# Clipping of two quantized linear layers moved from VectorE to GpSimd in a four-block kernel

**Trace summary.** How to read it: one execution, slowest core, us unless ns; L and a number is a source line. 1 busy time by engine, 2 the same in 40 slices (tenths; PEclk the granted TensorE clock), 3 DMA queues, 4 the chain that set the end, 5 groups by cost and what they waited for, 6 DMA issues and landing times.

```text
span 1236.4 us, 12066 instructions
## 1 busy us (share of the span) xinstructions
PE 902.8 (73%) x3972; PEld 496.1 (40%) x3972; DVE 880.7 (71%) x1118; ACT 655.1 (53%) x938; POOL 760.5 (62%) x631
## 2 busy tenths in 40 slices
PE   5323338886948688987958588997858588999488
PEld 3112216362334335563334235564334335555243
DVE  6788987778378977569377987669387987667311
ACT  2566448465636436755636445856637345846120
POOL 1258879785353768986262778987071778997000
PEclk9657558898878589998778588998888588999779
DMA  7303010000000004200000002300000001200000
GB/s 211 136 1 136 1 51 1 1 1 0 34 1 1 1 0 140 82 1 1 34 1 1 0 1 98 125 1 1 34 1 1 0 1 63 109 1 1 0 1 34
DMA packets 25640, 40.29 MB, mean 33 GB/s; under 512 B 7062, under 2 KB 9658, under 8 KB 25067
## 3 DMA queue, kind: packets, MB, share of 16 engines
q1 hardware_dynamic: 25578, 39.54, 9.2%
HBM read 35.34 MB, written 4.19 MB: 32 GB/s over the span
## 4 chain that ended last, share of the span: by engine, by line
PE 33%; DVE 22%; issue 16%; ACT 14%; POOL 13%; SPq 0%; DMA 0%; DVEq 0%; POOLq 0%; ACTq 0%
PE main L934 11%; PE main L749 7%; POOL ring L430 6%; POOL y L455 5%; DVE ring L1167 5%; PE main L697 4%; PE main L987 3%; DVE ring L1161 3%; PE main L765 3%; ACT fq L681 2%; PE main L772 2%; PE main L779 2%; ACT dA L582 2%; ACT L582 1%; ACT L681 1%
## 5 line engine op out<-in xcount | busy, mean ns | idle before, releaser
L455 POOL TENSOR_TENSOR y<-y,ring 128x512 f32<-128x512 f32 x256 | 332.1, 1299 | 158.9 <-ACT y L570 85.8
L1167 DVE TENSOR_TENSOR_SCAN ring<-dA,ring 128x512 f32<-128x512 f32 x256 | 311.0, 1216 | 66.3 <-ACT dA L582 63.6
L430 POOL TENSOR_TENSOR ring<-du,Bs 128x512 f32<-128x512 f32 x256 | 333.8, 1306 | 1.0 <-ACT Bs L577 1.0
L582 ACT ACTIVATE dA<-delta,A_c 128x512 f32<-128x512 f32 x256 | 173.9, 688 | 188.6 <-DVE ring L1167 187.9
L934 PE MATMUL main<-late,fq 128*128 128x512 f32 x512 | 229.4, 606 | 0.0
L1161 DVE TENSOR_TENSOR ring<-ring,bcC 128x512 f32<-128x512 f32 x256 | 169.3, 663 | 54.4 <-PE bcC L799 54.4
L749 PE MATMUL main<-hb,w_hl 128*128 128x256 f16 x1536 | 177.3, 275 | 18.4 <-ACT fq L681 14.9
L749 PEld LDWEIGHTS main<-hb,w_hl 128*128 128x128 f16 x1536 | 150.1, 99 | 49.1 <-ACT fq L681 18.3
L934 PEld LDWEIGHTS main<-late,fq 128*128 128x128 f32 x512 | 100.1, 195 | 119.3 <-issue 117.3
L437 POOL TENSOR_TENSOR ring<-ring,du 128x512 f32<-128x512 f32 x16 | 23.3, 1458 | 125.2 <-ACT ring L561 125.2
L987 PE MATMUL main<-UT,late 128*128 128x512 f32 x128 | 65.1, 657 | 10.9 <-DVE x L1331 9.6
(11 more groups left out here) (232 smaller groups left out, 1301.6 us busy)
## 6 DMA issues: line engine op xcount, KB each, us to landing
late<-in_L_ffn_w_dram SPq DMA_DIRECT2D x5, 4096.0 KB, 14.1
x<-in_x_dram SPq DMA_DIRECT2D x4, 1024.0 KB, 6.5
fq<-in_fside_BxS2xS_dram SPq DMA_DIRECT2D x4, 1024.0 KB, 5.2
out_dram<-x SPq DMA_DIRECT2D x4, 1024.0 KB, 11.5
c_sb<-in_ctx_dram SPq DMA_DIRECT2D x4, 512.0 KB, 8.7
late<-in_L_ffn_V_dram SPq DMA_DIRECT2D x1, 1024.0 KB, 12.0
late<-in_L_ffn_U_dram SPq DMA_DIRECT2D x8, 128.0 KB, 5.6
y<-in_L_ffn_W_dram SPq DMA_DIRECT2D x1, 1024.0 KB, 5.9
```

Source lines behind the costliest of these rows:

```text
L430: nc.gpsimd.tensor_tensor(ring[:, i % RING, :], du[:, e, :], Bs[:, n % 2, :], ALU.mult).then_inc(sems["dbu"], 1)
L455: nc.gpsimd.tensor_tensor(y[:, e, :], y[:, e, :], ring[:, i % RING, :], ALU.add).then_inc(sems["ysum"], 1)
L582: nc.scalar.activation(dA[:, i % 2, :], delta[:, e, :], ACT.Exp, scale=A_c[:, e, n:n + 1]).then_inc(sems["exp"], 1)
L1167: nc.vector.tensor_tensor_scan(r, dA[:, i % 2, :], r, 0.0, ALU.mult, ALU.add).then_inc(sems["scan"], 1)
```

**Starting point.**

| what | value |
|---|---|
| time, median of 3 runs (lowest to highest) | 1230.75 us (1229.84 to 1238.51) |
| the profiled execution's own time, its span | 1238.2 us, 1236.4 us |
| busy share of the span: TensorE, VectorE, GpSimd, ScalarE | 73%, 71%, 62%, 53% |
| chain that ended last: TensorE, VectorE, issue, ScalarE, GpSimd | 33%, 22%, 16%, 14%, 13% |
| median clip on VectorE: xn, fq, hb, c_sb | 1227, 1227, 1492, 678 ns, 4 of each |
| wait of TensorE for clips: weight loads, matmuls | 49.6, 42.2 us in all |
| GpSimd's scan instructions L430 and L455, mean | 1306 and 1299 ns, 256 of each |
| GpSimd idle ahead of the first L455 of one batch | 27.94 us, ended by ScalarE's y (L570) |

**Reference program.**

```python
def _smooth_quant_linear(x, w):
    amax_x = jnp.max(jnp.abs(x), axis=0)
    amax_w = jnp.max(jnp.abs(w), axis=0)
    s = jnp.sqrt(jnp.maximum(amax_x, EPS) / jnp.maximum(amax_w, EPS))
    s = jnp.maximum(s, EPS)
    xs = x / s
    ws = w * s
    x_scale = jnp.maximum(jnp.max(jnp.abs(xs), axis=-1, keepdims=True), EPS) / QMAX
    w_scale = jnp.maximum(jnp.max(jnp.abs(ws), axis=-1, keepdims=True), EPS) / QMAX
    x_q = jnp.clip(jnp.round(xs / x_scale), -QMAX, QMAX)
    w_q = jnp.clip(jnp.round(ws / w_scale), -QMAX, QMAX)
    return x_q @ w_q.T * x_scale * w_scale.T

def _expert_forward(xe, guw, dw):
    h = _smooth_quant_linear(xe, guw)
    gate, up = jnp.split(h, 2, axis=-1)
    a = jax.nn.silu(gate) * up
    return _smooth_quant_linear(a, dw)
...
x = x + _L0_xattn_ref(_layernorm(x, axis=-1), fside_BxS2xS2_0, ctx_1024)
x = x + _L0_ffn_ref(_layernorm(x, axis=-1), ...)
x = x + _L1_xattn_ref(ctx_1024, _layernorm(x, axis=-1), ...)
x = x + _L1_ffn_ref(_layernorm(x, axis=-1), ...)
```

**Change tried.** The four clips of a batch leave VectorE's list and enter GpSimd's: both of the first layer behind the third LayerNorm's statistics and ahead of scan step 0, and those of the second layer ahead of scan steps 10 and 12. Each layer gets a semaphore of GpSimd's (clip1_g, clip2_g) that counts its two sides, and TensorE's transposes wait for that one. Operation, operands and constants stay as they were.

```diff
@@ ORDER, "pool"
-        ("gate_z", 1, 1), ("smooth1", 0, 1), ("weights", 0, 1), ("scan_go", 0, 1), ("ln_x", 0, 1), ("scan", 0, 6), ("smooth2", 0, 1),
-        ("scan", 6, 11), ("ln_f", 0, 1), ("scan", 17, 36)),
+        ("gate_z", 1, 1), ("smooth1", 0, 1), ("weights", 0, 1), ("scan_go", 0, 1), ("ln_x", 0, 1), ("clip1", 0, 2), ("scan", 0, 6), ("smooth2", 0, 1),
+        ("scan", 6, 4), ("clip2", 0, 1), ("scan", 10, 2), ("clip2", 1, 1), ("scan", 12, 5), ("ln_f", 0, 1), ("scan", 17, 36)),
@@ ORDER, "dve"
-        ("ln_x", 0, 1), ("quant1", 0, 1), ("xt_x", 0, 1), ("weights", 5, 1), ("quant1", 1, 4), ("scan", 0, 4), ("gateup", 0, 1),
+        ("ln_x", 0, 1), ("quant1", 0, 1), ("xt_x", 0, 1), ("weights", 5, 1), ("quant1", 1, 2), ("scan", 0, 4), ("gateup", 0, 1),
...
-        ("scan", 7, 3), ("quant2", 0, 3), ("scan", 10, 2), ("quant2", 3, 1), ("scan", 12, 1), ("mixed", 0, 1), ("quant2", 4, 1),
+        ("scan", 7, 3), ("quant2", 0, 3), ("scan", 10, 3), ("mixed", 0, 1),
@@ gpsimd
+            def clip(stage, sides, g):
+                def go(b, when, a):
+                    after(pool, stage + "_r", b, T * (a + 1))
+                    nc.gpsimd.tensor_scalar(sides[a], sides[a], MAGIC - QMAX, MAGIC + QMAX, ALU.max, ALU.min).then_inc(sems[g], 1)
+                return go
...
+                      "clip1": clip("quant1", (xn[:], f_sb), "clip1_g"), "clip2": clip("quant2", (hb[:, :, 0:DC], c_sb[:]), "clip2_g")}
@@ tensor, quant1 and quant2
-                after(pe, "quant1_v", b, QUANT_SCALE + piece + 1)
+                after(pe, "clip1_g", b, piece + 1)
...
-                after(pe, "quant2_v", b, QUANT_SCALE + piece + 1)
+                after(pe, "clip2_g", b, piece + 1)
@@ vector, quant
-                def clipped(b, a, side):
-                    after(dve, stage + "_r", b, T * (a + 1))
-                    nc.vector.tensor_scalar(side, side, MAGIC - QMAX, MAGIC + QMAX, ALU.max, ALU.min).then_inc(sems[stage + "_v"], 1)
```

More of the change, by code:

```diff
@@ L157 @@
        "cmax1_v": 2, "cmax1_p": 2, "smooth1_r": 2, "smooth1_v": 5, "smooth1_g": 1, "smooth1_p": 2, "du_g": T,
-       "quant1_m": 2, "quant1_v": QUANT_SCALE + 2, "quant1_r": 2 * T, "quant1_p": 2 * DK + 1, "quant1_a": 2 * DK + 1, "gateup_p": T, "gateup_v": T,
+       "quant1_m": 2, "quant1_v": QUANT_SCALE, "clip1_g": 2, "quant1_r": 2 * T, "quant1_p": 2 * DK + 1, "quant1_a": 2 * DK + 1, "gateup_p": T, "gateup_v": T,
        "silu_a": 1, "silu_v": 2, "cmax2_v": 2, "cmax2_p": 1, "smooth2_r": 1, "smooth2_v": 5, "smooth2_g": 1, "smooth2_p": 1,
-       "quant2_m": 2, "quant2_v": QUANT_SCALE + 2, "quant2_r": 2 * T, "quant2_p": 2 * CK + 1, "quant2_a": 2 * CK + 1,
+       "quant2_m": 2, "quant2_v": QUANT_SCALE, "clip2_g": 2, "quant2_r": 2 * T, "quant2_p": 2 * CK + 1, "quant2_a": 2 * CK + 1,
        "down_p": T, "down_m": T, "down_v": 1, "up0_p": FK // 2, "up0_a": FK, "up1_p": FK // 2, "up1_a": FK,
@@ L473, in _ @@
                       "ln_x": inv_std("x", "ln_x"), "smooth1": root("smooth1", T), "smooth2": root("smooth2", CK),
-                      "scan_go": scan_go, "scan": scan, "scan_end": scan_end}
+                      "scan_go": scan_go, "scan": scan, "scan_end": scan_end,
+                      "clip1": clip("quant1", (xn[:], f_sb), "clip1_g"), "clip2": clip("quant2", (hb[:, :, 0:DC], c_sb[:]), "clip2_g")}
             walk("pool", pool, stages)
@@ L1237, in go @@
                         smoothed(b, piece, (left, right)[piece])
-                    elif piece == 2:
+                    else:
                         scales(b)
-                    else:
-                        clipped(b, piece - 3, (left, right)[piece - 3])
                 return go
```

**Outcome.** New time over old: 1.0509, so slower.

The kernel with the change takes 1295.3 us (median of 4 runs, 1293.04 to 1296.21), the kernel before 1230.32 us in the same runs. The ratio is 1.0509, with a 95% interval of 1.0463 to 1.0555: slower by 5%, 65 us.

A forecast was written before the change was run, and what follows sets the result against it. No engine is busy throughout; what counts is when clipped sides reach TensorE's transposes and VectorE and GpSimd return to the scan. Gains of 0.2 to 1 us per batch, about 3 us in all, give 1228 us, range 1217 to 1250.

The forecast's parts named there:

- the bound: GpSimd's clip of 2048 elements: at most the 4.64 us of its two-input pass, since a clip reads one tensor.
- The slacks of the first layer: Third batch, rounding's release to TensorE taking each side: 2.1 us for xn, 2.5 for fq, so slower clips just fit.
- the sum of the second: Second layer: first side some 2 us sooner, second near 709.9 not 708.98, later scan inputs; net 0 to 0.5 us gained.
- GpSimd would wait here anyway: First layer: GpSimd would otherwise be waiting where it now does the clips; no cost was given.
- VectorE's freed time: First layer: VectorE can run two scan steps earlier, worth perhaps 0.7 us before the gate-up eviction.
- the assumed price: GpSimd's clip: 2.1 us for a first-layer side, 1.1 us for a second-layer one.
- The strongest slower way: GpSimd's clip costs 4.6 us: fq 4.3 us late, second layer about 3; about 1255 us. Slower by over 1%: 0.22.

**Why the prediction was wrong.**

The prediction expected 1228 us, in a range of 1217 to 1250, and a small gain; the kernel took 1295.3 us against 1230.3.

**The main cause is the length of GpSimd's clip.** The prediction took 2.1 us for 2048 elements and 1.1 us for 1024, from a write-only fill (four times its 0.52 us for 512 elements is 2.1 us; the 1.9 us in its text does not follow from it), and held GpSimd's two-input pass of 4.64 us to be an upper bound, since a clip reads one tensor. The clips last 7.08 and 3.62 us. With GpSimd's clips cut to widths that last 2.1 and 1.1 us, everything else as in the change, the kernel took 1231.27 us against 1229.46: nearly all of the 65 us were gone. The step that failed is the bound: it assumed that the number of input tensors sets GpSimd's pace, and that a two-operation instruction with constants is no slower than a plain subtraction. With one of the two operations left out the clip still took 5.36 us, more than that bound, and the kernel 1274.6 us.

The Trainium skill, page "GPSIMD Engine Reference", section 4.1 "Engine selection", calls GpSimd's one-input elementwise work roughly line-rate; the trace disagrees, with 7.08 us against VectorE's 1.23 for the same clip, and the measurement decides.

**How the length costs time.** In the third batch's first layer, rounding of the second side ends 2.45 us behind the first (the starts of VectorE's two clips, 658.99 and 661.44 before), but GpSimd does the two clips one after the other, 14.15 us. TensorE took the second side 4.92 us after the first clip could start, and now takes it at 14.28 us: 9.4 us later. Behind it stand ScalarE's copies, the gate-up product, and the start of y that the scan's sums need. From the second side's transposes to y it took another 1.4 us longer (6.65 us against 5.26), and the first clip could start 1.0 us sooner after the scales' reciprocal (2.88 us against 3.89): together the 9.7 us that this layer lost there. The 1.4 us fall where TensorE, which now idles between the sides, ran at a lower clock. The rows below are, for the kernel before, TensorE's matmuls ahead of the transposes and the window of the second side, and for the kernel after, the windows of the first and of the second side; the columns of a window are the stretch, its length, the busy time of TensorE, its weight loads, VectorE, ScalarE and GpSimd (instructions in brackets), then the granted clock, the DMA share and GB/s:

```profile
650.39 10.88 PE L749 MATMUL main<-late,W_hl 128*128 128x512 f16 x36 [0.99 <-DVE late L1079]
```

```profile
663.90:668.00 4.10, 3.58 (x26) 2.83 (x27) 3.50 (x5) 3.61 (x7) 0.00 (x0) 1.00 0.02 4
```

```profile
697.50:704.60 7.10, 3.85 (x16) 3.08 (x16) 1.80 (x2) 2.97 (x5) 7.07 (x1) 0.50 0.00 0
704.60:709.90 5.30, 5.25 (x25) 4.68 (x26) 0.23 (x1) 2.97 (x5) 2.50 (x2) 0.54 0.00 0
```

Before, TensorE had the full 2.4 GHz at the second side (1.00), coming from 10.9 us of matmuls back to back; after, behind waits of 5.40 and 3.30 us, 1.2 GHz for nearly all of it (0.50 and 0.54), and the 16 transposes of the second side spread over 3.77 us instead of 2.64 (663.91 to 666.55).

**Through TensorE, not through GpSimd's list, in the first layer.** With only the first layer's clips on GpSimd the kernel took 1276.4 us, 47 over the kernel before. With one scan input made ahead of those clips, the one that VectorE needs before the gate-up eviction, it took 1276.8: nothing came back. In the trace of the change, too, that input was ready about 3.7 us before ScalarE's decay for the same scan step, so the other path is real but shorter here. With GpSimd clipping a scratch tile, somewhat longer, and the real sides in time from VectorE, VectorE waited 10.95 us for that input and the kernel took 1307.8 us. That hold-up was 3.5 us longer than the change's; less these, some 7.4 us of the wait would be left (an estimate). Taking the late sides away alone would therefore not have saved the change. In the second layer, about 18 us, both waits are in the trace, and no run separates them. In the third batch the first tile's product and the scales that the eviction needs were there at 761.82, and VectorE, behind scan steps that had waited for GpSimd, began it at 763.15. By these two times (an estimate) the late side alone would cost some 4 of the 5.3 us.

**The slacks of the first layer were right, the sum of the second was not.** The prediction gave the first layer's two sides 2.1 and 2.5 us before TensorE would wait in the third batch. With clips of 2.1 us the first side's transposes began 6.11 us after the scales' reciprocal, against 6.01 before, and those of the second side were held by ScalarE's copies and not by the clip. For the second layer it expected a gain of 0 to 0.5 us, with the second side 0.9 us late. Its own terms (702.97, two clips of 1.1 us, and two scan steps of 1306 and 1299 ns) give 710.4 and not 709.9, so 1.4 us late. With the short clips that side ended 1.45 us later after the reciprocal than before (9.42 against 7.97 us), and the layer was 0.3 us longer in every batch (15.05 us against 14.74 in the last one, from the reciprocal of the scales to the eviction).

**"GpSimd would wait here anyway" was wrong in the first batch.** In the other three GpSimd idled 16 us ahead of the first clip. In the first batch it was still splitting weights, and had three scan inputs to make:

```profile
87.57 14.17 POOL L476 TENSOR_TENSOR w_hl<-late,w_hl 128x2048 f16<-128x2048 f32 x3
101.69 3.71 POOL L430 TENSOR_TENSOR ring<-du,Bs 128x512 f32<-128x512 f32 x3
105.49 7.08 POOL L446 TENSOR_SCALAR xn<-xn 128x2048 f32<-128x2048 f32 x1
```

VectorE began that clip at 101.14. These 4 us are why the first batch lost 14.6 us in its first layer and the others 9.7 to 11.0. They do not go by the length of the clip: with the short clips the first batch's first layer was still 5.1 us longer than before (18.89 us against 13.82), and the others 0.15 to 0.6. The prediction put this term at nothing.

**VectorE's freed time bought nothing in the first layer.** The prediction counted on 0.2 to 1 us a batch. VectorE did run two scan steps earlier, and then stood still. This is VectorE in the kernel with the short clips:

```profile
656.83 2.30 DVE L1174 TENSOR_TENSOR_SCAN ring<-dA,ring 128x512 f32<-128x512 f32 x2
659.04 0.66 DVE L1168 TENSOR_TENSOR ring<-ring,bcC 128x512 f32<-128x512 f32 x1
...
666.64 1.22 DVE L1174 TENSOR_TENSOR_SCAN ring<-dA,ring 128x512 f32<-128x512 f32 x1 [6.94 <-ACT dA L589]
```

The third step's decay stands behind ScalarE's copies of the first side, so the gate-up eviction began 14.57 us after the scales' reciprocal, against 14.42 in the kernel before. Even at the assumed price the whole change was no gain: ratio 1.0023, interval 1.0007 to 1.0039.

**The strongest slower way had the right cause and too small a size.** It put GpSimd's clip at 4.6 us, up to 28 us in all, and 1255 us. With a one-operation clip, measured at 5.36 us, the loss was already 45 us. At 4.6 us nothing was run.

**What to carry to other kernels.**

Before work is moved to another engine, find that operation, on that engine, in some trace; a row of another operation bounds it only if it was measured to. Here a clip cost 5.8 times as much on GpSimd as on VectorE (7.08 against 1.23 us), and two in a row on a path with 2.5 us of slack cost about 10 us a batch. Busy time taken from an engine is worth what it can do next: look at the wait that stands behind the removed piece before a gain is counted.

**What the runs showed of the hardware.**

- GpSimd's two-operation TENSOR_SCALAR in f32 goes by length: 2.10 us for 568 elements a partition, 3.63 for 1024, 7.08 for 2048, which is 3.37 ns an element (from the last two) and 0.2 us besides. With one operation it is 2.53 ns an element (5364 and 2772 ns). GpSimd's TENSOR_TENSOR over 2048, with two inputs and an f16 output, took 4.64 us.
- VectorE and GpSimd slow each other. In the kernel before, VectorE's clip of hb took 1492 ns in the median, beside a scan input of GpSimd, and its clip of c_sb, of the same shape, 678. While VectorE clipped the real sides, single pieces of the scratch clip on GpSimd took up to 1937 ns, against 901 in the median. The Trainium skill, page "SBUF — State Buffer", section "Who interferes with whom", says that a VectorE instruction in a two-port mode and a GpSimd instruction hold a shared pair of ports in turn, the later one blocked until the other is done. The piece of 1937 ns, which began 0.05 us behind a VectorE clip of 1.23 us, agrees with it. The next slow piece does not: it began 0.38 us ahead of the other clip and took 1.81 us, while that clip kept its 1.23. Starts on GpSimd are rough in a profile, and no run here tells which instruction held the ports.
